# Reordering the start of a gated attention and mixture-of-experts kernel: mask before context, tanh later, the scores of pair 1 earlier, and two shifts further on

### Which function is being tuned?

```python
# x, ctx: (32, 64, 256); mask: (32, 64); 2048 tokens; 8 experts, H=256, I=512
def attention(h, ctx, mask):
    scores = einsum('bsd,bmd->bsm', h, ctx) / sqrt(256)
    scores = where(mask[:, None, :], scores, -1e30)
    out = einsum('bsm,bmd->bsd', softmax(scores), ctx)
    return where(any(mask, -1)[:, None, None], out, 0)

def experts(h):
    route = sigmoid(h @ router_w)
    best, prob = argmax(route, 1), max(route, 1)
    out = 0
    for e in range(8):
        y = (silu(h @ gate_w[e]) * (h @ up_w[e])) @ down_w[e]
        out += where(best == e, y, 0)
    return out * prob

x = x + tanh(g_xattn) * attention(layernorm(x), ctx, mask)
x = x + tanh(g_ffn) * experts(layernorm(x))
```

### Which lines change?

Six shifts of order; no operation is added or dropped, except that fillers (`busy`) on TensorE become two ahead of the mask's pick products in place of three and two around the first transposed probabilities. The mask's transfer is issued before those of the first context. The tanh comes after the first x evacuation and the second centring, and pair 1's x is evacuated before pair 0's exponent. Pair 1's scores precede the transposed probabilities of pair 0. VectorE does the one-hot work of the early tokens during the last pair instead of the one before, and TensorE's early ranks follow the last readout. The gate matrix of expert 1 is split before expert 0 begins, and its up matrix within expert 0.

```diff
@@ scalar
             act.dma_start(router[:, :, :], router_w.rearrange("(k p) e -> p k e", p=P)).then_inc(router_in, 16)
+            act.dma_start(mask_sb[:, :], mask).then_inc(mask_in, 16)
             for t, c in enumerate((C0, C1)):
                 act.dma_start(ctxT[:, 0, :, c:c + P], ctx_t[0, :, :, t, :]).then_inc(ctxT_in[0], 16)
-            act.dma_start(mask_sb[:, :], mask).then_inc(mask_in, 16)
             act.dma_start(gates[:, :], gates_in.partition_broadcast(P)).then_inc(gates_in_sem, 16)
...
             centred(0)
+            evacuate_x(0)
+            centred(1)
             act.wait_ge(gates_in_sem, 16)
             act.activation(tanhs[:, :], gates[:, :], ACT.Tanh).then_inc(tanh_ready, 1)
-            evacuate_x(0)
-            centred(1)
+            evacuate_x(1)
             for k in range(PAIRS):
                 exponent(k)
...
                 x_logits(k)
                 if k + 1 < PAIRS:
-                    evacuate_x(k + 1)
+                    if k > 0:
+                        evacuate_x(k + 1)
                     context_logits(k)
...
             split_hi(0, 2)
+            split_hi(1, 0)
             normalised(0, 0)
...
                     if more and i == 0:
-                        split_hi(e + 1, 0)
+                        split_hi(e + 1, 0 if e > 0 else 1)
                 if more:
                     x_hi(e + 1)
-                    split_hi(e + 1, 1)
+                    if e > 0:
+                        split_hi(e + 1, 1)
                     split_hi(e + 1, 2)
@@ vector
             stats1(1)
-            dve.wait_ge(valid_done, 1)
-            dve.wait_ge(tanh_ready, 1)
-            dve.tensor_scalar(coef_x[:, :], ps_r[0][:, 0:T], tanhs[:, 0:1], None, ALU.mult).then_inc(coef_ready, 1)
             for k in range(PAIRS):
-                maximum(k)
+                if k != 1:
+                    maximum(k)
                 if k == 0:
+                    dve.wait_ge(valid_done, 1)
+                    dve.wait_ge(tanh_ready, 1)
+                    dve.tensor_scalar(coef_x[:, :], ps_r[0][:, 0:T], tanhs[:, 0:1], None,
+                                      ALU.mult).then_inc(coef_ready, 1)
                     stats1(2)
+                    maximum(1)
...
-                if k == EARLY + 2:
+                if k == EARLY + 3:
                     met(eq_at)
                     met(among(0, T1))
                     chosen(0, 0, T1)
...
             for b in range(NB):
                 first_lo(b)
+            split_lo(1, 0)
             for e in range(E):
...
                     if more and i == 1:
-                        split_lo(e + 1, 0)
+                        split_lo(e + 1, 0 if e > 0 else 1)
                 if more:
                     x_lo(e + 1)
-                    split_lo(e + 1, 1)
+                    if e > 0:
+                        split_lo(e + 1, 1)
                     split_lo(e + 1, 2)
@@ tensor
             transpose_x(0)
+            busy(ps_s[1][:, :], 2)
             pe.wait_ge(any_ready, 1)
...
             scores(0)
             transpose_x(1)
             context_logits(0)
-            busy(ps_s[1][:, :], 3)
+            scores(1)
             transpose_p(0)
-            busy(ps_s[1][:, :], 2)
-            for k in range(1, PAIRS - 1):
+            context_logits(1)
+            readout(0)
+            transpose_x(2)
+            transpose_p(1)
+            for k in range(2, PAIRS - 1):
                 scores(k)
                 readout(k - 1)
                 transpose_x(k + 1)
...
             scores(PAIRS - 1)
             readout(PAIRS - 2)
-            early_ranks()
-            base_of_late_ranks()
             context_logits(PAIRS - 1)
             transpose_last_p()
             readout(PAIRS - 1)
+            early_ranks()
+            base_of_late_ranks()
             busy(pf_g[1][:, :], 20)
```

### What does the profiler show before the change?

The page is one execution under the profiler, slowest core; times in us unless marked ns, Lnnn a source line. Parts: engine busy times, 40 slices in busy tenths (PEclk is TensorE's granted clock), DMA queues, the critical chain, the costliest instruction groups (busy, mean ns, idle before and its releaser), DMA issues.

```text
span 152.7 us, 3137 instructions
## 1 busy us (share of the span) xinstructions
PE 140.2 (92%) x1027; PEld 124.7 (82%) x1027; DVE 110.5 (72%) x286; ACT 100.0 (65%) x229; POOL 78.8 (52%) x120
## 2 busy tenths in 40 slices
PE   7779999999987879999999999999999999999850
PEld 2568999999534438998999999999999999999850
DVE  0446899979887982669869778878888798797420
ACT  0536787785869654778688688688598598574300
POOL 7954358640420877750674478077277554605251
PEclk9999999999999999999999999999999999999995
DMA  4892668578969328963665467556639300100110
GB/s 133 253 316 69 196 173 261 154 244 227 325 213 279 109 54 293 362 231 101 219 201 172 141 204 192 150 196 192 201 136 280 116 34 31 57 4 34 41 55 27
DMA packets 21893, 25.48 MB, mean 167 GB/s; under 512 B 2378, under 2 KB 16722, under 8 KB 21872
## 3 DMA queue, kind: packets, MB, share of 16 engines
q1 hardware_dynamic: 18832, 20.73, 43.8%
q0 software_dynamic: 2048, 4.22, 8.8%
q10 hardware_dynamic: 992, 0.28, 0.8%
HBM read 21.27 MB, written 4.47 MB: 169 GB/s over the span
## 4 chain that ended last, share of the span: by engine, by line
PE 68%; DMA 7%; issue 6%; ACT 6%; DVE 4%; POOL 3%; ACTq 2%; POOLq 1%; DVEq 0%
PE ps_s L1081 6%; PE pf_u L1251 6%; PE pf_u L1253 5%; PE pf_u L1252 5%; PE pf_g L1253 5%; PE pf_g L1251 5%; PE pf_g L1252 5%; PE ps_r L1114 5%; PE ps_w L1065 4%; PE pf_y L1266 4%; PE pf_y L1265 4%; PE pf_y L1267 4%; DMA xg<-rows_by_token,slot_idx 4%; DMA gates<-in_gates 3%; PE pf_y L1276 3%
## 5 line engine op out<-in xcount | busy, mean ns | idle before, releaser
L470 POOL DMA_INDIRECT out<-yo,slot_idx x24 | 26.2, 1092 | 37.5 <-DVE yo L967 22.3
L460 POOL DMA_INDIRECT xg<-rows_by_token,slot_idx x24 | 28.7, 1196 | 13.5 <-issue 7.0
L928 DVE TENSOR_TENSOR w_lo<-w_raw,w_hi 128x1024 fp32r<-128x1024 f32 x24 | 28.7, 1223 | 1.3 <-ACT w_hi L618 1.3
L649 ACT ACTIVATE hT_hi<-h 128x288 fp32r<-128x288 f32 x32 | 14.2, 444 | 19.8 <-DVE h L949 19.4
L618 ACT ACTIVATE w_hi<-w_raw 128x1024 fp32r<-128x1024 f32 x24 | 24.3, 1048 | 0.0
L954 DVE TENSOR_TENSOR hT_lo<-h,hT_hi 128x288 fp32r<-128x288 f32 x32 | 14.6, 457 | 10.2 <-ACT hT_hi L649 9.3
L1251 PE MATMUL pf_u<-fxT_hi,w_hi 128*128 128x288 f32 x64 | 19.6, 306 | 0.3 <-DVE w_lo L928 0.3
L1251 PE MATMUL pf_g<-fxT_hi,w_hi 128*128 128x288 f32 x64 | 19.7, 307 | 0.1
L949 DVE TENSOR_TENSOR h<-sl,pf_u 128x288 f32<-128x288 f32 x32 | 14.4, 452 | 6.5 <-ACT sl L644 3.6
L1253 PE MATMUL pf_g<-fxT_lo,w_hi 128*128 128x288 f32 x64 | 19.0, 296 | 0.0
L1253 PE MATMUL pf_u<-fxT_lo,w_hi 128*128 128x288 f32 x64 | 18.9, 295 | 0.0
(11 more groups left out here) (192 smaller groups left out, 333.9 us busy)
## 6 DMA issues: line engine op xcount, KB each, us to landing
w_raw<-in_gate_w SPq DMA_DIRECT2D x8, 512.0 KB, 3.7
w_raw<-in_up_w SPq DMA_DIRECT2D x8, 512.0 KB, 4.9
w_raw<-in_down_w SPq DMA_DIRECT2D x8, 512.0 KB, 5.1
row<-in_x SPq DMA_DIRECT2D x8, 256.0 KB, 3.8
ctx_sb<-in_ctx SPq DMA_DIRECT2D x8, 256.0 KB, 4.1
ctxT<-in_ctx_t SPq DMA_DIRECT2D x14, 128.0 KB, 2.8
rows_by_token<-row SPq DMA_DIRECT2D x1, 1032.0 KB, 10.8
rows_by_token<-row SPq DMA_DIRECT2D x1, 774.0 KB, 4.8
```

The costliest lines, as they stand in the source:

```text
L460: pool.indirect_dma_start(xg[0:n, e % XR, b, :], None, table, bass.IndirectOffsetOnAxis(ap=slot_idx[0:n, at:at + 1], axis=0), bounds_check ...
L470: pool.indirect_dma_start(out_v, bass.IndirectOffsetOnAxis(ap=slot_idx[0:n, at:at + 1], axis=0), yo[0:n, e % 2, b, :], None, bounds_check= ...
L928: dve.tensor_tensor(w_lo[:, s, m, :], w_raw[:, e % RAW, m, :], w_hi[:, s, m, :].bitcast(F32), ALU.subtract).then_inc(wlo_ready, 1)
```

### How fast was the old version?

| what | value |
|---|---|
| median of 3 runs | 155.58 us (154.65 to 156.73) |
| the profiled execution | 154.66 us |
| its span in the profile | 152.7 us |
| TensorE busy | 140.2 us, 92% of the span |
| VectorE, ScalarE, GpSimd busy | 110.5, 100.0, 78.8 us |
| chain that ended last | TensorE 68%, DMA 7%, issue 6%, ScalarE 6%, VectorE 4% |

### What happened to the run time?

The kernel now needs 3.9% less time.

| | before | with the change |
|---|---|---|
| median, lowest to highest | 155.92 us (154.65 to 157.46, 6 runs) | 149.87 us (148.78 to 151.85, 6 runs) |
| ratio, 95% interval | | 0.961 (0.954 to 0.968) |
| the profiled execution, its span | 154.66 us, 152.7 us | 149.94 us, 148.0 us |
| TensorE busy | 140.2 us | 136.7 us |

The kernel became 6.05 us faster by medians. The forecast was 1.7 us, and its range ended at 152.5 us.

What follows compares the result with a forecast made beforehand. TensorE was taken to set the pace wherever the change acts. Start -1.8, last pair +0.1, splits -0.3 and weight fetch +0.3 sum to -1.7 us: 155.6 becomes 153.9 us, range 152.5 to 155.3.

Steps and rivals of the forecast that it cites:

- the size of the start's gain: Kernel start: scores of pair 2 should start near 16.4 us, not 18.27, 1.8 us gained and carried forward by later pairs.
- the copy of pair 0's x leaves the tanh's wait: Kernel start, ScalarE: with mask first and tanh later, xcT would be ready near 7.9 us; scores of pair 0 waited until 9.41.
- pair 1's scores fill the wait for the first probabilities: Kernel start, TensorE: pair 1's scores replace five fillers (1.1 us) in the wait for pair 0's probabilities; ScalarE becomes the limit.
- the two fillers ahead of the mask's products: Kernel start, TensorE: at 0.45 us each cold, they push pair 0's scores to about 8.6 us, a gain of 0.8 us.
- The last pair: Last pair: maximum 0.4 us sooner, but one-hot work of about 1.0 us enters VectorE's 0.64 us idle; zero, perhaps 0.1 us lost.
- The splits: Expert 1: early splits remove TensorE's 0.32 us wait for w_lo at 70.06 us; 0.3 us gained.
- a contending weight fetch: Expert 3's 512 KB fetch, near 59 us instead of 65.11, competes with expert 1's gathers: 0.3 us charged; at worst 2 us delay.

### Why was the prediction wrong?

The main cause of the 6 us is the start of the kernel: waits went from it, and TensorE's first matmuls stopped running at half speed. With the start's edits alone the kernel took 151.98 us where the kernel before took 156.83, 4.85 us less (ratio 0.962, 0.953 to 0.970), and the whole change, beside it, took 150.32 us, 6.5 us less (ratio 0.957).

**The step that failed is the size of the start's gain, forecast at 1.8 us.** The forecast read the order rightly: the copy of pair 0's x leaves the tanh's wait, and pair 1's scores fill the wait for the first probabilities. But it took 18.27 us, the start of pair 2's scores in one trace, as the old start; it charged the two fillers ahead of the mask's products 0.45 us each as a pure delay, which put pair 0's scores at 8.6 us and pair 2's at 16.4; and it had no term for TensorE's clock. Both ends of the difference were off. Three traces with the old start (the kernel before, and it with the splits or with the last pair's edits added) have 18.27, 19.92 and 20.43 us, 19.5 in the mean. The four traces with the new start and no further fillers have 15.71, 15.80, 15.26 and 14.29 us, 15.3 in the mean. That is 4.3 us, and the runs of the start alone gave 4.2 and 4.85 us by medians, 1.8% and 3.8% by their ratios.

**The missing term is TensorE's clock.** In the old order the way from pair 0's scores to pair 2's took 7.19 us at full speed (9.41 to 16.60 us, with fillers in the waits), and 8.86, 10.88 and 11.40 us in the three traces of it without added fillers, where the scores of pair 0 took 2.18 us. So the half clock cost 1.7 to 4.2 us in these traces. In the trace with only the last pair's edits TensorE was at full speed by 6 us, then stood idle for 1.54 us ahead of the mask's products, and had a granted clock of 0.50 (1.2 GHz) from 9 to 17 us. The fillers that the forecast booked as a cost go with the high clock. In all four traces with no filler between the first transposes and pair 0's scores, these took 2.18 us; in the six with such fillers they took 1.17 to 1.19 us five times and 1.84 us once. Up to pair 0's scores TensorE's program with mask first and tanh later alone differs from that with all of the start's edits only in two such fillers. The executions without a trace agree in part: the mean granted clock was under 0.97 in 37 of 81 executions with the old start and no added fillers, and in none of the 50 others, of which ten had mask first and tanh later alone; a high mean can still hide slow matmuls, as the trace of the kernel before does. Of the kernel before's 59 executions in the experiments, the 30 under 0.97 took 156.8 us in the mean and the other 29 took 154.9.

**What the clock and the order are worth apart.** With fillers alone in the old order's waits, seven of them, the kernel took 153.43 us instead of 155.31 (ratio 0.990, 0.985 to 0.995). With mask first and tanh later, no filler and no moved scores, it took 152.25 us instead of 155.52 (ratio 0.990, 0.983 to 0.998), and in its trace pair 2 started 2.05 us earlier than in the kernel before though pair 0's scores were as slow. So each of the two gives about 1.5 us by the ratios and 1.9 and 3.3 us by medians. How they share the whole is not shown, for with both in place other waits set the start: in the first trace of the whole change the tanh waited for the gates until 10.65 us and held back pair 1's scores to 11.39, where in the second, with the gates there in time, they started at 10.04 and pair 2's at 14.29.

**The trace it argued from was a lucky one.** The profiled execution of the kernel before took 154.66 us, against a median of 155.92 over six. The two traces differ by 4.72 us in their executions' times; the 1.26 us between that profile and the median nearly make up the 6.05 us measured.

**The last pair, forecast at nothing or 0.1 us lost: right.** From pair 2's scores to the last pair's first x update the trace has 22.06 us before and 22.06 after, and all ten traces have 21.99 to 22.13. VectorE's idle 0.64 us ahead of that update is gone, filled by the one-hot work that moved in, and with these edits alone the ratio was 1.004 (0.997 to 1.012).

**The splits, forecast at 0.3 us gained and 0.3 us charged for a contending weight fetch: the net was about 0.6 us gained, not zero.** The fetch did start early, 1.1 us after expert 0's first matmul. ScalarE's longest wait for expert 1's rows was 0.48 us, against 0.94 before; the three other traces with the splits have 0.31, 1.03 and 1.07, and the five others without them none to 0.78. So a cost of the fetch is neither shown nor ruled out, but none of it ate the gain. From expert 0's first matmul to the last indirect store, four traces with the splits took 89.67, 89.99, 90.47 and 90.01 us, mean 90.0, and six without took 90.40, 91.11, 90.32, 90.28, 90.91 and 90.67, mean 90.6. That is 0.6 us, though the two groups overlap. With the splits alone the kernel took 155.15 us against 155.52, ratio 0.996 (0.988 to 1.004), which agrees with it and does not show it.

**1.25 us of the difference between the two traces is not tied to the change.** From the start of the last indirect store to the end of the span it took 4.07 us before and 2.82 after. Over all ten traces it was 2.7 to 2.9 us in five and 4.1 to 4.4 us in five, with the whole change in both groups (2.82 and 4.44). What decides between the two was not found.

Left open: 4.3 us for the start and 0.6 us for the splits leave about 1 us of the measured 6.05 without a cause. Three traces of the old start are few, and with the last pair's edits alone, which the ratio puts at nothing, the median moved by 1.5 us as well.

### What carries over to other kernels?

Before costing a start from one trace, compare the duration of the same matmuls early and late: eight score matmuls that took 2.18 us at 9 us and 1.14 us at 20 us say that the stretch is at half clock. A filler there is not only a delay: with them in the waits the early matmuls ran fast in five of six traces. But fillers where the clock is already up cost their own time, about 0.65 us for three here. Look at the spread of the times as well; one profile does not describe a kernel whose executions range over 6 us. And when a chain waits in a queue behind a small transfer, here the gates, move what does not need it ahead of the wait.

### What did the runs show of the hardware?

- The granted clock's column can read 1.00 while TensorE runs at half speed. In the kernel before it reads so from 9 to 12 us, where the scores took 2.18 us; in another trace the same matmuls took 2.18 us and the column read 0.50. The kernel before, the stretch as it was given with all its columns (PE, PEld, DVE, ACT, POOL, granted clock, DMA share, GB/s):

```profile
10.00:11.00 1.00, 1.00 (x7) 1.00 (x6) 0.00 (x0) 0.16 (x1) 0.94 (x9) 1.00 1.09 374
```

- A clock that has risen can fall within the start: TensorE was fast at 6.13 us and slow at 9.03 after idle times of 1.07 and 1.54 us around 0.66 us of work, and stayed slow for about 8 us though it was busy all the time from 9 us on (the kernel before with the last pair's edits alone). Another start with idle times of 1.35 and 0.94 us stayed fast.
- The transfer of 1 KB of gates, issued at 3.41 us in both profiles, let its tanh start at 8.67 us in the kernel before and 10.65 in the kernel with the change; the eight other traces have 8.29 to 9.83 us.
